# Ten warming products on the matrix of the mean, and the first expert's first half loaded and split later

**Trace summary.** One profiled execution on the slowest core, in us unless ns is written; L12 is line 12 of the kernel. 1 busy time (PEld: TensorE's weight loads), 2 busy tenths in 40 slices (PEclk: granted clock), 3 DMA queues, 4 the chain that ended last, 5 costly groups with the idle time before them and its releaser, 6 DMA issues.

```text
span 205.4 us, 3365 instructions
## 1 busy us (share of the span) xinstructions
PE 197.5 (96%) x1205; PEld 162.0 (79%) x1205; DVE 135.5 (66%) x310; ACT 91.7 (45%) x190; POOL 5.0 (2%) x16
## 2 busy tenths in 40 slices
PE   5999999999999999999999999999999999999992
PEld 5865845636646668998899999999999999999981
DVE  0467444247478676976958787878778787877542
ACT  2233453505336365594554544545363635453331
POOL 7200000000000000000000000000000000000000
PEclk9999999999999999999999999999999999999998
DMA  3999999999999999400889494492798600000003
GB/s 117 418 411 408 408 394 370 414 405 409 413 407 409 406 415 419 172 5 0 27 153 208 81 265 20 162 181 12 269 80 27 23 2 3 0 0 0 3 0 89
DMA packets 11440, 41.09 MB, mean 200 GB/s; under 512 B 1376, under 2 KB 2592, under 8 KB 11424
## 3 DMA queue, kind: packets, MB, share of 16 engines
q1 hardware_dynamic: 11184, 40.65, 64.0%
q10 hardware_dynamic: 240, 0.23, 0.4%
HBM read 39.03 MB, written 0.46 MB: 192 GB/s over the span
## 4 chain that ended last, share of the span: by engine, by line
PE 81%; DMA 10%; DVE 3%; SPq 2%; ACT 2%; issue 1%; DVEq 0%
PE scores L967 29%; PE ptb L1003 17%; PE ob L967 8%; PE scores L1085 8%; DMA rows<-ctx_n 8%; PE ob L1057 6%; DMA wq<-wproj 2%; PE ptb L870 2%; PE ptb L930 1%; PE scores L870 1%; SPq L321 1%; PE mb L887 1%; PE mb L1045 1%; PE ptb L896 1%; PE ob L920 1%
## 5 line engine op out<-in xcount | busy, mean ns | idle before, releaser
L511 ACT CAST hhi<-rows 128x448 fp32r<-128x448 f32 (+1 forms) x33 | 18.2, 555 | 51.0 <-DVE rows L798 44.9
L804 DVE TENSOR_TENSOR hlo<-rows,hhi 128x448 fp32r<-128x448 f32 (+1 forms) x33 | 20.1, 612 | 19.5 <-ACT hhi L511 19.3
L967 PE MATMUL scores<-x2hi,whi 128*128 128x448 f32 (+1 forms) x116 | 30.5, 345 | 0.2 <-issue 0.2
L967 PE MATMUL scores<-x2lo,whi 128*128 128x448 f32 (+1 forms) x116 | 29.9, 339 | 0.0
L967 PE MATMUL scores<-x2hi,wlo 128*128 128x448 f32 (+1 forms) x116 | 29.7, 338 | 0.0
L683 DVE TENSOR_TENSOR wlo<-ring,whi 128x768 fp32r<-128x768 f32 x28 | 26.8, 958 | 2.5
L1003 PE MATMUL ptb<-hhi,wlo 128*128 128x448 f32 (+1 forms) x70 | 24.0, 343 | 0.0
L1003 PE MATMUL ptb<-hlo,whi 128*128 128x448 f32 (+1 forms) x70 | 24.0, 342 | 0.0
L1003 PE MATMUL ptb<-hhi,whi 128*128 128x448 f32 (+1 forms) x70 | 23.9, 342 | 0.0
L430 ACT CAST whi<-ring 128x768 fp32r<-128x768 f32 x28 | 23.3, 831 | 0.0
L1057 PE MATMUL ob<-rows,probsT 125*56 125x256 f32 x192 | 21.9, 381 | 0.3 <-DMA rows<-ctx_n 0.3
(11 more groups left out here) (194 smaller groups left out, 260.1 us busy)
## 6 DMA issues: line engine op xcount, KB each, us to landing
rows<-ctx_n SPq DMA_DIRECT2D x24, 512.0 KB, 13.1
ring<-ctx_t SPq DMA_DIRECT2D x24, 500.0 KB, 8.8
ring<-wffn SPq DMA_DIRECT2D x14, 768.0 KB, 8.9
rows<-w32T SPq DMA_DIRECT2D x6, 224.0 KB, 11.2
first<-wffn SPq DMA_DIRECT2D x1, 768.0 KB, 10.6
first<-wffn SPq DMA_DIRECT2D x2, 384.0 KB, 15.2
x<-xp SPq DMA_DIRECT2D x1, 512.0 KB, 5.6
wkv<-wproj SPq DMA_DIRECT2D x1, 512.0 KB, 10.3
```

Source lines behind the costliest of these rows:

```text
L511: act.copy(hhi[b % 2][:, t], hid[b % 2][:, t]).then_inc(hhi_done, 1)
L804: dve.tensor_tensor(hlo[b % 2][:, t], hid[b % 2][:, t], hhi[b % 2][:, t].bitcast(F32), ALU.subtract).then_inc(hlo_done, 1)
L967: ins = mm(dst, w[k], xx[:, k, t], start=n == 0, stop=n == 3 * KD - 1)
```

**Starting point.**

| what | value |
|---|---|
| median of 3 runs | 206.64 us (206.47 to 207.6) |
| the profiled execution's own time | 207.18 us |
| its span in the profile | 205.4 us |
| TensorE busy | 197.5 us, 96% of the span |
| VectorE, ScalarE, GpSimd busy | 135.5, 91.7, 5.0 us |
| chain that ended last, by engine | TensorE 81%, DMA 10%, VectorE 3%, ScalarE 2% |
| granted TensorE clock, mean of the span | 0.997 of full speed |
| DMA from 55 to 70 us | 407 GB/s, all queues' engines busy |
| one transfer of `first`, first half | 768.0 KB |

**Computes.**

```python
# x: 8 x 56 tokens of 256; ctx: 8 x 1500 cached rows of 256, used as keys and as values
h = layernorm(x)
q, k_new, v_new = h @ wq.T, h @ wk.T, h @ wv.T
k, v = concat([ctx, k_new]), concat([ctx, v_new])          # per batch entry: 1500 + 56 keys
x = x + softmax(q @ k.T / 16) @ v @ wo.T                   # no masking
h = layernorm(x)
p = softmax(h @ router_w.T)                                # 8 experts, top-p of 0.9
w = the probabilities kept by top-p, zero elsewhere
x = x + sum over e of w[:, e] * ((silu(h @ gate[e].T) * (h @ up[e].T)) @ down[e].T)   # 512 hidden
```

**Change tried.** TensorE's products at the start become ten instead of six and read `average` instead of the identity; GpSimd fills `average` first, before the identity, and TensorE starts the products once that one constant is made. The transfer of the first half of expert 0's weights (768 KB) moves behind the context rows of entries 4 and 5 (pair two, counted from zero), ahead of those of entries 6 and 7 (pair three). The splits of its two chunks move from the last step of the loop over pairs, where ScalarE did them first of all and VectorE between the maxima of the scores, to the end of that loop. No arithmetic of the output changes.

```diff
--- before.py
+++ after.py
@@ -58,8 +58,8 @@
 EPS = 1e-5
 TOP_P = 0.9
 MASKED = -3.0e38
-WARM = 6
-IDENT_STEPS, CONSTS = 3, 12
+WARM = 10
+AVERAGE_STEPS, IDENT_STEPS, CONSTS = 1, 3, 12
 USED = HALF + SQ
 
 
@@ -366,10 +366,10 @@
             for b in (6, 7):
                 for part in range(SB):
                     load_columns(b, part)
-            load_first(0)
             for part in range(SB):
                 for b in (4, 5):
                     load_rows(b, part)
+            load_first(0)
             for part in range(SB):
                 for b in (6, 7):
                     load_rows(b, part)
@@ -400,11 +400,10 @@
                 ins.then_inc(consts_ready, 1)
                 pool.wait_ge(consts_ready, built[0])
 
+            made(pool.memset(average[:, :], 1.0 / D))
             made(pool.memset(ident[:, :], 0.0))
             made(pool.affine_select(out=ident[:, :], in_=ident[:, :], compare_op=ALU.not_equal, fill=1.0, base=0,
                                     pattern=[[-1, P]], channel_multiplier=1))
-
-            made(pool.memset(average[:, :], 1.0 / D))
 
             made(pool.memset(mask[:, :], MASKED))
             made(pool.memset(mask[0:HALF, 0:SQ], 0.0))
@@ -473,9 +472,6 @@
                 if m == 2:
                     act.wait_ge(rw_in, 16)
                     act.copy(rws_hl[:, :, 0:E], rws[:, :, :]).then_inc(rws_ready, 1)
-                if n == 3:
-                    for u in range(2):
-                        split_hi(u)
                 if 0 <= r:
                     router_exp(r)
                 act.wait_ge(negmax_ready, n + 1)
@@ -496,6 +492,8 @@
                     act.copy(x2hi[:, :, x * PT:(x + 1) * PT], x2T_cols).then_inc(x2hi_ready, 1)
                 if 0 <= o:
                     attention_to_sbuf(o)
+            for u in range(2):
+                split_hi(u)
 
             def silu(s):
                 act.wait_ge(up_ready if s < HALVES else gate_ready, s + 1)
@@ -729,8 +727,6 @@
                     if n == 0 and j >= 1:
                         dve.wait_ge(kvhi_ready, j)
                         dve.tensor_tensor(kvlo[:, j - 1], wkv[:, j - 1], kvhi[:, j - 1].bitcast(F32), ALU.subtract).then_inc(kvlo_ready, 1)
-                    if n == 3 and j < 2:
-                        split_lo(j)
                 if n == 0:
                     dve.wait_ge(k_ps, 2)
                     dve.tensor_copy(kT[:, 1, :], k_banks[1][:, 0:TOK]).then_inc(k_dve, 1)
@@ -772,6 +768,8 @@
                     tokens_lo(x, slice(x * PT, (x + 1) * PT), x2T_cols)
                 if 0 <= o:
                     attention_lo(o)
+            for u in range(2):
+                split_lo(u)
 
             def gated(s):
                 t = STEPS[s][1]
@@ -873,9 +871,10 @@
 
 
 
+            pe.wait_ge(consts_ready, AVERAGE_STEPS)
+            for i in range(WARM):
+                mm(tail[:, 0:P], average[:, :], average[:, :], start=True, stop=True)
             pe.wait_ge(consts_ready, IDENT_STEPS)
-            for i in range(WARM):
-                mm(tail[:, 0:P], ident[:, :], ident[:, :], start=True, stop=True)
 
             def tokens_transposed(h):
                 for k in range(KD):
```

**Predicted.** TensorE, busy for 96% of the span, was taken to bound nearly all of it. Terms of -1.1, -0.3 and +0.2 us summed to -1.2 us, giving 205.4 us, with a range of 204.6 to 206.7 us.

**Outcome.** Faster: a run takes 0.93% less time than it did.

The changed kernel takes 205.30 us (median of 7 runs, 205.15 to 205.51) against 206.64 us before (median of 7, 206.47 to 208.22): a ratio of 0.9907, 95% interval 0.9883 to 0.9932, so about 1.3 us less. Not only the median moved: the 7 runs of before spread over 1.75 us and those of after over 0.36 us.

The account below looks back on a forecast made before the run.

Parts of the forecast that it names:

- The parts add up: 1.1 us of head, 0.3 us of rows, less 0.2 us of splits.: Whole kernel: gains at the start and at pair two's rows, less the late splits' cost, sum to -1.2 us.
- Ten products close the hole before the mean of the query weights.: Kernel start: ten products end near 5.5 to 5.9 us, closing TensorE's 0.84 us idle; full clock when the mean begins.
- The head gives 1.1 us.: Kernel start: full clock saves about 1.0 us on the mean, 0.4 on the first projection; tokens take back 0.2 to 0.3.
- The prediction's own terms: Kernel start: mean about 1.0 us shorter, first query projection 0.4 us shorter, 0.2 to 0.3 us lost to the tokens.
- the tokens' landing: Kernel start: tokens land near 6.8 us and take back some 0.2 to 0.3 us of the gain.
- The rows give 0.3 us.: Weighted sums of pair two: moving the transfer removes TensorE's wait of 0.26 us for the context rows.
- the rows land 1.9 us earlier: Load queue: moving 768 KB, at 407 GB/s, lets pair two's context rows land about 1.9 us earlier.
- The late splits cost 0.2 us.: Loop's end: two VectorE subtractions of about 0.9 us each, mostly in 1.5 us of idle time, charged 0.2 us.
- The way to a slower kernel: Clock rises no sooner, slow products delay the mean 0.4 us, splits cost 0.8 us: about 207.5 us; chance 0.07.

**Why the prediction of 205.4 us was right, and which of its terms were not.**

**The main cause.** Two things had to be changed together. Before the change the time was the later of two: TensorE's own path, whose first 13 us differ from one execution to the next (with the same old start the first scores began at 12.48 us in one traced execution and at 12.88 us in another), and the landing of the context rows of pair two, which were queued behind 768 KB of weights that are needed later. With the new start TensorE ran at full clock from 3.83 us on in place of 9.68 us in the profiled executions, so ahead of the mean of the query weights and not behind it, and came 1.53 us earlier to the first scores; the new order lets the rows land in time for that. The rows alone held every execution of two kernels that had only the new start, or all but the new order, near 206.7 us: with the new start alone 206.69 us (206.43 to 206.78), with only the transfer put back 206.69 us (206.43 to 206.94). With the new order but the old start the median was 206.68 us too, but the executions ran from 205.40 to 207.39 us. With both it is 205.30 us, and all of its runs lie within 0.36 us. Each part alone brought about 0.4 us against the kernel before on the same chip (207.04 us there), and the pair 1.3 us (against the 206.64 us measured with it).

The medians of the kernel before need care. On the chip of most runs its executions fall into two groups: of the 31, 16 took 206.38 to 207.04 us and 15 took 207.63 to 208.76 us, and the median is the top of the lower group. With the new start alone every execution lies where the lower group does, so what it took away is the upper group; only with the new order does the time go below both.

**"The parts add up: 1.1 us of head, 0.3 us of rows, less 0.2 us of splits."** The sum of 1.2 us was near the measured 1.34 us, partly by luck. Its terms were read from one profiled execution, and against that one the profiled execution of the changed kernel gained 2.0 us (207.18 to 205.15 us): the terms together were 0.8 us short, and the sum was then taken off a median that lies 0.54 us below that execution. The prediction did say that without the new order an earlier TensorE would only wait longer for the rows. That is what happened with the new start alone: TensorE came 1.49 us earlier to the scores of pair three (53.23 against 54.72 us) and stood 1.10 us for the rows. But a sum gives each part a price of its own, and here neither has one: the time is the later of two, a maximum.

**"Ten products close the hole before the mean of the query weights."** The hole is the stretch in which TensorE stands idle between its first products and that mean. In the profiled execution it was not closed: the prediction priced ten products at 0.49 us each, the slow rate, to end at 5.5 to 5.9 us; they ended at 4.82 us, because the last of them ran quicker (of their records the shortest took 274 ns, the middle one 421 ns), and a hole of 0.62 us was left. In the execution traced with only the transfer put back, whose start is the same, they ended at 5.38 us and left none; the mean took 1.10 us in both. With six products from 0.99 us it took 1.10 us behind a hole of 1.69 us, in an execution of 205.31 us. So the hole is not what decides.

What was right is that the mean then runs at full speed: 1.10 us in place of 2.08 us, near the factor of two between 1.2 and 2.4 GHz. The clock record of the trace shows it: full speed is granted from 3.83 us after the change and from 9.68 us before it, and equal instructions change their pace at just these moments (the records of the ten products start 0.21 us apart up to 3.71 us and 0.11 us apart from 3.88 us). In the four traced executions with the first product at 0.99 us full speed began at 3.83 to 4.98 us, ahead of the mean; in the three with the first product at 1.78 us it began at 7.94 to 10.85 us, and the mean took 1.89 to 2.08 us. One of these three had ten products and no hole at all. A late start can be quick too, by its time: with ten products from 1.78 us the best execution took 205.21 us.

The Trainium skill, "TensorE: Matmul & The Clock Gate", Part 1, says that the clock starts at the lower level and that the moment of its rise is not tied to the kernel's start, so that one program has a differing number of slow products from run to run. The traces agree: in three executions with the same ten products from 0.99 us full speed began at 3.83, 4.45 and 4.98 us. The same section counts the slow start as under 1% of a kernel and advises against fitting a count of slow products; here the new start saved 1.5 us of 207 us, 0.7%, which agrees, and yet it was worth taking.

**"The head gives 1.1 us."** Mis-sized: 1.53 us in the two profiles (the first scores start at 10.95 us against 12.48 us). These are the places in the timelines, first of before and then after (the transposes of the tokens, the first four records of the query projection, the first scores):

```profile
7.42 0.95 PE L870 MATMUL ptb<-ident,x 112*128 112x112 f32 x4
...
8.91 1.37 PE L896 MATMUL ob<-rows,wq 128*128 128x224 f32 x4
...
12.48 1.90 PE L1085 MATMUL scores<-ring,qT 128*64 128x500 f32 x8
```

```profile
6.57 0.60 PE L868 MATMUL ptb<-ident,x 112*128 112x112 f32 x4
...
7.75 0.99 PE L895 MATMUL ob<-rows,wq 128*128 128x224 f32 x4 [0.20 <-ACT rows L435]
...
10.95 1.90 PE L1084 MATMUL scores<-ring,qT 128*64 128x500 f32 x8
```

The prediction's own terms held: the mean ends 1.09 us earlier (0.98 us shorter, 0.11 us earlier begun), the tokens' landing takes 0.24 us of that back (their transposes start 0.85 us earlier), and the first four records of the query projection are 0.38 us shorter (0.99 against 1.37 us). The term left out is the transposes and what follows them up to the projection, which took 1.49 us before (7.42 to 8.91) and 1.18 us after (6.57 to 7.75): 0.31 us more, since they too had run ahead of the rise of the clock (a record took 0.39 us before and 0.26 us after).

**"The rows give 0.3 us."** They gave 0.48 us in the profiles. The 48 records of pair two's weighted sums, with the wait among them, took 0.45 us less (5.18 us from the first start to the start of the next step against 5.63 us), of which only 0.26 us had been shown as idle: the ends of TensorE's instructions are modelled, and busy time had hidden the rest of the wait. The forecast that the rows land 1.9 us earlier held: with only the transfer put back the last of them landed at 64.64 us, in the changed kernel at 62.76 us, 1.88 us earlier.

**"The late splits cost 0.2 us."** They cost nothing that shows: TensorE waits 0.28 us for the low part ahead of the last projection after the change as before, and the point came 2.00 us earlier (77.10 against 79.10 us), like all around it. VectorE did the two subtractions in 1.83 us at 69.22 us; before the change it had stood idle there for 1.10 us ahead of the router's maximum and 0.43 us ahead of the residual, so the two subtractions fell into idle time.

**The way to a slower kernel**, slow products to the end that hold the mean back, did not come with this start in any of the 7 runs. It showed when the ten were held until 1.78 us: they then ended at 6.41 us by their modelled ends, the mean began at 6.21 us and took 1.89 us, and that execution took 206.51 us (median of ten 205.89 us). Even so it was not slower than the kernel before.

**What to carry to other kernels.**

When two causes hold the same point, one of them a transfer, price them as a maximum: a test of either alone shows little (here 0.4 us each) and both together much more. Look down a load queue for bytes that are needed late and stand ahead of bytes that are needed soon; moving 768 KB behind the rows cost nothing here. Where one program's times fall into two groups, profile more than one execution before trusting a wait in it: the wait for the rows that showed as 0.26 us before was 1.1 us once the start was quick.

**What the runs showed of the hardware that had not been expected.**

The spread of a kernel can sit in its first 10 us. The kernel before ran from 206.38 to 208.76 us in 31 runs on one chip; with the new start and the old order the range there was 206.43 to 206.78 us, with both changes 205.15 to 205.51 us in 7 runs.

The queue's own pace hung on TensorE a little too: in the kernel before the transfers dipped between 32 and 36 us, with the new start alone they did not. The table of stretches (us, then busy time of each engine, clock, DMA share, GB/s), first of before, then with the new start alone:

```profile
32.00:34.00 2.00, 2.00 (x22) 1.21 (x20) 1.13 (x3) 0.00 (x0) 0.00 (x0) 1.00 1.00 380
34.00:36.00 2.00, 2.00 (x22) 1.24 (x18) 0.55 (x4) 1.60 (x5) 0.00 (x0) 1.00 0.94 334
```

```profile
32.00:34.00 2.00, 2.00 (x22) 1.28 (x20) 0.99 (x6) 1.10 (x3) 0.00 (x0) 1.00 1.04 416
34.00:36.00 2.00, 2.00 (x22) 1.23 (x18) 0.00 (x0) 1.71 (x6) 0.00 (x0) 1.00 1.03 408
```

That fits the last third of pair two's sums starting at 65.06 us with the new start alone and at 65.51 us before, although both waited for the same transfer: a part of the context is loaded only once TensorE has used the buffer, so an earlier TensorE also lets the queue go on earlier. The other two executions with a late clock dipped there too (to 350 and 306 GB/s). It was not tested by itself. What makes the clock of one execution rise earlier than that of another stays open as well: TensorE worked without a hole for 2.84 us from its first product to the rise in the changed kernel, and for 6.16 us with the ten products started at 1.78 us. Only one execution of each kernel was traced.
